# Attention with a maximum pass ahead of the exponentials: 26 heads of lead in place of 32, and the maxima turned and spread later in a group

**Profile.** How to read it: one execution, slowest core, us unless ns; L and a number is a source line. 1 busy time by engine, 2 the same in 40 slices (tenths; PEclk the granted TensorE clock), 3 DMA queues, 4 the chain that set the end, 5 groups by cost and what they waited for, 6 DMA issues and landing times. The chain is left out here.

```text
span 1960.4 us, 27457 instructions
## 1 busy us (share of the span) xinstructions
PE 1593.1 (81%) x7934; PEld 978.5 (50%) x7935; DVE 1289.3 (66%) x2532; ACT 919.4 (47%) x1697; POOL 592.5 (30%) x636
## 2 busy tenths in 40 slices
PE   5869899999997799999975796899983589852980
PEld 3432233333333455666654453799971466651760
DVE  3658778888883158888886698466654577645332
ACT  3543667777775266666652218233321344412430
POOL 5430000000000113333222000666637777201736
PEclk9986999999998899999986898899995899975985
DMA  3442411212211000000000500455563233112785
GB/s 104 153 144 63 139 51 54 66 54 62 59 41 32 1 1 1 22 22 22 22 33 32 236 1 1 138 168 169 170 137 116 83 100 100 33 63 56 187 139 178
DMA packets 103667, 159.47 MB, mean 81 GB/s; under 512 B 17485, under 2 KB 82125, under 8 KB 102861
## 3 DMA queue, kind: packets, MB, share of 16 engines
q1 hardware_dynamic: 84366, 105.77, 16.3%
q0 software_dynamic: 19200, 52.45, 11.3%
HBM read 101.15 MB, written 56.62 MB: 80 GB/s over the span
## 5 line engine op out<-in xcount | busy, mean ns | idle before, releaser
L637 DVE TENSOR_REDUCE arena<-ps 128x1 f32<-128x512 f32 x512 | 322.3, 683 | 75.8 <-PE ps L438 72.7
L596 ACT ACTIVATE arena<-ps 128x512 f32<-128x512 f32 x512 | 293.6, 598 | 113.9 <-PE ps L464 107.4
L1543 POOL DMA_INDIRECT arena<-z_dram,arena x208 | 200.3, 963 | 239.1 <-DVEq L93 137.2
L438 PE MATMUL ps<-arena 96*128 96x512 bf16 x512 | 189.4, 401 | 22.3 <-DMA arena<-split_dram 17.1
L464 PE MATMUL ps<-arena 99*128 99x512 bf16 x512 | 196.3, 388 | 8.5 <-DMA arena<-arena 8.3
L1884 POOL DMA_INDIRECT arena<-y_dram,arena x128 | 130.4, 1019 | 42.9 <-issue 35.7
L1794 PE MATMUL ps<-arena 128*128 128x128 f32 x1152 | 141.9, 276 | 0.0
L474 PE MATMUL ps<-arena 128*32 128x512 f32 x1024 | 138.2, 612 | 0.7 <-ACT arena L596 0.3
L1794 PEld LDWEIGHTS ps<-arena 128*128 128x128 f32 x1152 | 136.0, 193 | 0.1
L1011 PE MATMUL ps<-arena 128*128 128x256 f32 x512 | 115.5, 384 | 12.6 <-ACT arena L1108 12.6
L1560 ACT ACTIVATE arena<-ps 128x512 f32<-128x512 f32 x104 | 62.3, 599 | 126.3 <-PE ps L1553 126.2
(11 more groups left out here) (260 smaller groups left out, 3129.6 us busy)
## 6 DMA issues: line engine op xcount, KB each, us to landing
y_dram<-arena SPq DMA_DIRECT2D x104, 256.0 KB, 2.3
arena<-split_dram SPq DMA_DIRECT2D x384, 64.0 KB, 2.3
split_dram<-arena SPq DMA_DIRECT2D x8, 1536.0 KB, 5.4
z_dram<-arena SPq DMA_DIRECT2D x16, 512.0 KB, 3.0
zT_dram<-arena SPq DMA_DIRECT2D x8, 512.0 KB, 2.6
arena<-zT_dram SPq DMA_DIRECT2D x8, 512.0 KB, 7.4
arena<-in_w_gu SPq DMA_DIRECT2D x1, 4096.0 KB, 19.7
out<-arena SPq DMA_DIRECT2D x16, 256.0 KB, 2.5
```

The costliest lines, as they stand in the source:

```text
L438: pe.matmul(ps[:, i % 3, :], q6[0:SROWS, r, h, qt * P:(qt + 1) * P], k6[0:SROWS, r, h, :], start=True, stop=True).then_inc(s1_done, 1)
L596: act.activation(pT[:, kt % 2, h, :], ps[:, 3 + (g * 16 + c) % 3, :], ACT.Exp).then_inc(exp_done, 1)
L637: dve.tensor_reduce(nmax[:, qt, h:h + 1], ps[:, i % 3, :], AX.X, ALU.max, negate=True).then_inc(max_done, 1)
L1543: pool.indirect_dma_start(out=self.x[:, s, n, :], out_offset=None, in_=self.source, in_offset=bass.IndirectOffsetOnAxis(ap=self.d.tokens[: ...
```

**Starting point.**

- time, median of 3 runs: 1958.84 us (1956.38 to 1959.88)
- profiled execution, its own time: 1962.27 us
- its span: 1960.4 us
- PE busy over the span: 1593.1 us (81%)
- DVE busy: 1289.3 us (66%)
- ACT busy: 919.4 us (47%)
- maximum reductions, L637, DVE: x512, 322.3 us, mean 683 ns
- exponentials, L596, ACT: x512, 293.6 us, mean 598 ns
- first-pass tiles, L438, PE: x512, 189.4 us
- second-pass tiles, L464, PE: x512, 196.3 us

**Reference program.**

```python
q, k, v = jnp.split(qkv, 3, axis=-1)
q = q.reshape(B, S, H, DH)          # 8, 512, 16 heads, 16
k = k.reshape(B, S, H, DH)
v = v.reshape(B, S, H, DH)
scores = jnp.einsum('bqhd,bkhd->bhqk', q, k) / jnp.sqrt(jnp.float32(DH))
attn = jax.nn.softmax(scores, axis=-1)
ctx = jnp.einsum('bhqk,bkhd->bqhd', attn, v).reshape(B, S, D)
attn_out = ctx @ out_proj_w.T + out_proj_b
```

**Patch.** The lead of the maximum pass over the second scores goes from two groups (32 tiles) to 26 tiles. Before the loop, group 1 gets 10 of its 16 first-pass tiles in place of all 16. In the loop the first six places of a group's 16 finish the maxima of group g+1 and the other ten begin those of group g+2. DVE's split follows the tile that ends a group, now the sixth of a step in place of the sixteenth. PE turns the maxima of group g+1 after second-pass tile 10 in place of tile 3, and ACT copies them out after exponential 10 in place of 5. The amount of work is the same.

```diff
--- before.py
+++ after.py
@@ -321,7 +321,7 @@
         free[0] = STAGE1
         W_O = take(KC * D).rearrange("p (k d) -> p k d", k=KC)
         RING = 4
-        AHEAD = 2
+        LEAD = 26
         q6 = take(RING * G4 * S, BF16).rearrange("p (r h t) -> p r h t", r=RING, h=G4)
         k6 = take(RING * G4 * S, BF16).rearrange("p (r h t) -> p r h t", r=RING, h=G4)
         vaug = take(2 * TT * NH * 32).rearrange("p (s t h e) -> p s t h e", s=2, t=TT, h=NH)
@@ -501,7 +501,7 @@
             for n in range(8):
                 maxima(0, 0, n, 1)
             turn_maxima(0, 0, 0)
-            for n in range(8):
+            for n in range((LEAD - 16) // 2):
                 maxima(1, 1, n, 1)
             pe.wait_ge(wo_in, 16)
             pe.wait_ge(k_ones, 1)
@@ -515,10 +515,10 @@
                     before = u > 0 or not first
 
                     def look(first, end):
-
-                        if not last or u + AHEAD < PAIR:
-                            for i in range(first, end):
-                                maximum(g + AHEAD, u + AHEAD, i // 2, i % 2, pair * 2 + (u + AHEAD) // RING + 1)
+                        for j in range(g * 16 + LEAD + first, min(g * 16 + LEAD + end, GROUPS * 16)):
+                            n = j // 16
+                            maximum(n, n % PAIR, j % 16 // 2, j % 2, n // RING + 1)
+
                     scores(g, u, 0, use)
                     look(0, 1)
                     scores(g, u, 1, use)
@@ -530,8 +530,6 @@
                     scores(g, u, 3, use)
                     if before:
                         turn_context(g - 1)
-                    if not (last and u == PAIR - 1):
-                        turn_maxima(g + 1, u + 1, g - NG if project else 0)
                     scores(g, u, 4, use)
                     look(4, 6)
                     scores(g, u, 5, use)
@@ -545,6 +543,8 @@
                     scores(g, u, 9, use)
                     values(g, u, 1, 0)
                     scores(g, u, 10, use)
+                    if not (last and u == PAIR - 1):
+                        turn_maxima(g + 1, u + 1, g - NG if project else 0)
                     look(9, 11)
                     scores(g, u, 11, use)
                     look(11, 12)
@@ -615,7 +615,7 @@
                             keep_context(g - 1)
                         if c == 12 and (u >= NG or not first):
                             keep_tile(g - NG)
-                        if c == 5 and not (last and u == PAIR - 1):
+                        if c == 10 and not (last and u == PAIR - 1):
                             keep_maxima(g + 1, u + 1, pair * 2 + (u - 1) // RING + 1)
 
             step(0, True, False)
@@ -667,25 +667,26 @@
 
             dve.memset(vaug[:, :, :, :, HD:].rearrange("p s t h e -> p (s t h) e"), 1.0).then_inc(ones_ready, 1)
             dve.sem_inc(max_done, 1)
-            for g in range(AHEAD):
-                for n in range(16):
-                    maximum(g, n)
-                split(g, g, first=(g == 0))
+            for n in range(16):
+                maximum(0, n)
+            split(0, 0, first=True)
+            for n in range(LEAD - 16):
+                maximum(1, n)
 
             def step(pair, first, last):
                 for u in range(PAIR):
                     g = pair * PAIR + u
-                    there = not last or u + AHEAD < PAIR
                     before = not (first and u == 0)
                     for n in range(16):
-                        if there:
-                            maximum(g + AHEAD, n)
+                        j = g * 16 + LEAD + n
+                        if j < GROUPS * 16:
+                            maximum(j // 16, j % 16)
+                            if j % 16 == 15:
+                                split(j // 16, j // 16 % PAIR)
                         if n == 0 and (u > NG or not first):
                             residual(g - NG - 1)
                         if n == 3 and before:
                             normed(g - 1, (u - 1) // NG % 2, (u - 1) % NG)
-                    if there:
-                        split(g + AHEAD, u)
 
             step(0, True, False)
             for pair in range(1, B // 2 - 1):
```

**Effect.** The edit hardly moved the run time (-0.42%).

| | before | after |
|---|---|---|
| median | 1959.74 us (1956.38 to 1963.23, 8 runs) | 1951.98 us (1946.14 to 1955.19, 8 runs) |
| span of the profiled execution | 1960.4 us | 1952.9 us |
| after / before | | 0.9958, 95% interval 0.9943 to 0.9974 |

What follows compares the result with a forecast made beforehand. The prediction took PE to bound attention. It summed 3 us won at the start and 1 to 8 us in the groups, likeliest 3 to 4, to a forecast of 1952.5 us, range 1944 to 1960.

Steps and rivals of the forecast that it cites:

- PE sets the pace, and only its own gaps can be won: In attention PE is busy 89.18 of 90 us and a group takes 13.66 us, so only PE's gaps can be won.
- The waits for DVE at the group's head: PE's loads wait 0.61 us at first tiles, 0.46 at values; about 0.3 and 0.1 real, at most 12 us over 29 groups.
- The start gives 3.4 us, and 0.5 to 1 us comes back at the end: Six fewer first-pass tiles ahead of the loop save 3.4 us; the last groups, with fewer such tiles, return 0.5 to 1.
- The late turn costs 0 to 0.5 us a group by maxima that land late: Maxima reach SP about 4 us later, leaving 3.5 to 3.8 us before use: 0 to 0.5 us new waiting in each group.
- The sum for the groups was 1 to 8 us: Gain over attention's groups after the new waiting takes back half or more: 1 to 8 us, likeliest 3 to 4.
- The strongest way to the other side: Last spread lands about 0.7 us or more late in every group: 6 us slower, about 1965 us; chance of slower 0.15.

**Why the prediction was right in its time, and where a step missed.**

It said 1952.5 us, and it was 1951.98. The direction and the main mechanism held; that the time came out within 1 us is luck, since several terms that follow were mis-sized or missing and cancel. The main cause of the measured 0.4% is that DVE's 1 us split no longer stands ahead of the first reductions of a group, less what the late turn that it demands costs. The first part of each group fell from 3.69 to 2.99 us and the rest grew from 9.97 to 10.47 us; over the 24 periods from group 5 to 29 that is 327.89 us down to 323.43 us. Two runs show it: with the turn of the maxima moved late alone the kernel took 1972.63 us, and with the split moved as well, under the old lead of 32 tiles, 1952.60 us, against 1960.04 us for the kernel before.

**PE sets the pace, and only its own gaps can be won.** Held. DVE's idle time was no room for anything by itself: what counted was where in PE's order a reduction ended late.

**The waits for DVE at the group's head are worth 0.4 us of PE, 0.3 at the first tiles and 0.1 at the values.** The larger term held: the pair of first-pass tiles with the wait between them took 0.72 us before and 0.43 after, 0.29 us less. The smaller one missed. The weight loads of the values still wait for DVE's normalisation, 0.43 us in place of 0.46, and the step from the last score tile to the values went from 0.34 to 0.32 us only. What else left the first part is the turn of the maxima, 0.32 us, with a gap of 0.09 us ahead of it; it took nearly the same at its new place (0.33 and 0.09). That the wait of a weight load (0.61 us in the kernel before) is not PE's loss was the right reading. The Trainium skill, "TensorE: Matmul & The Clock Gate", Part 2, Step-by-step, says that weight loads are pulled ahead of matmuls in flight; the trace agrees, with weight loads idle for 0.61 us where the matmuls lost 0.29.

**The start gives 3.4 us, and 0.5 to 1 us comes back at the end.** Held for the lead itself: the stretch to the first second-pass tile fell from 20.79 to 17.21 us, and in the last groups the lead of 26 costs 25.68 us against 24.72 with the lead of 32 and the same turn. Missed was that the late turn costs the last groups a further 1.6 us (23.09 to 24.72).

**The late turn costs 0 to 0.5 us a group by maxima that land late.** This step missed, in place and in kind. In groups 5 to 29 no matmul is late: the projection (0.87 us) stands between, and the maxima land 0.1 us or less before they would cost anything. In groups 1 to 4, which have no projection yet, PE idles 0.78 us a group, and this takes back their whole gain: 39.47 us for three periods became 40.00. The cost in groups 5 to 29 is another one, which I hadn't put in the sum. Before, the turn stood in a hole in which PE would have waited for DVE anyway; with the turn alone moved away the first part stayed as long (3.70 us) and the rest grew by 0.50 us: 0.33 for the turn, 0.09 for the gap ahead of it, and 0.08 for the turn of a context tile that now waits for ACT's copy of the maxima. Moving the split as well then took 0.70 us off the first part, which leaves the 0.20 us that each group gained. With the turn one place earlier, ahead of a values product, a group takes 0.32 us less, and the kernel took 1935.15 us. So the two terms of the sum for the groups were right in total (0.4 less 0.2) through a cost of the size that I gave to a different mechanism.

**The sum for the groups was 1 to 8 us.** Its own terms give a wider one: 0.4 us less 0 to 0.5 us, times 29, is 3 us lost to 12 us won. Measured were 4.5 us won in the periods from group 5 to 29 and 0.5 us lost in those from 1 to 4.

**The strongest way to the other side**, maxima that land 0.7 us late in every group, happened in the first groups only.

**What the sum left out: the clock and one long wait.** In the two profiled executions the full clock came at 179.2 us before and 169.2 us after, with the first tile at 147.58 and 147.90 us. This goes with most of the 2.2 us up to the values of group 0 and the 1.5 us up to those of group 1: with the old start and the late split the clock rose at 171.0 us, its first tile at 145.79, and those two stretches were as short as after (5.31 and 13.34 us). Another 1.7 us lie in the step from group 4 to 5, where PE waits 8.26 us before and 5.59 us after for maxima that are issued behind the weights of the next stage.

Whether this is chance or comes from the change is open. In the three kernels with the split behind the sixth tile the clock rose 4.0, 4.4 and 5.0 us after the first second-pass tile, in the two with the split at the group's end 10.8 and 8.1 us. In those two, PE waits for DVE once in that stretch (0.37 and 0.36 us), and in the other three it doesn't. And without these three stretches the traces give 4.9 us for the change and 2.2 us for the late split with the lead of 32, where the medians moved by 7.8 and 7.4 us (by the intervals, at least 5.1 and 3.5). So a part of the early clock seems to return in other executions, but there is one trace of each kernel, and no run isolates it. The Trainium skill, "TensorE: Matmul & The Clock Gate", Part 1, says that the point of the rise varies between runs of one kernel; no run here can show that, since each kernel has one trace. The other stages differ by up to 8 us among five traces of the same code, so the sum of a trace need not be that of the medians to a microsecond.

**What to carry to other kernels.**

When a fixed instruction order has a hole in which an engine waits, work that stands in the hole is free; move it away and the hole stays, with the work paid elsewhere. So fix the wait (here the other engine's split) and then look for the next free place: in another wait, or right ahead of matmuls that it overlaps with, as the narrow ones did here. A lead counted in tiles instead of whole groups lets a burst on the second engine fall where the first one is busy with something else; with the old lead the same place for the burst took a second buffer, and gave the same period of 13.46 us.

When a result travels by DMA to a place in the same loop, measure the time from issue to use in the shortest iteration, not in the common one: here the groups without a projection were about 0.9 us shorter and paid 0.78 us of waiting each, where the others had 0.1 us or less to spare. And look at what is issued ahead of it on the same queue: the one group whose maxima stood behind the next stage's weights waited 5.6 to 8.3 us.

**What the runs showed of the hardware that I had not expected.**

- Four turning matmuls with 12 columns cost 0.33 us among full-width matmuls, with a gap of about 0.1 us ahead, and about 0.2 us when they stand right ahead of matmuls with 32 columns (1.18 us for both kinds, 1.00 us for the latter alone), which start before the last of them (398.64 and 398.69 us).
- From SP's first issue to PE going on, the four small transfers of the maxima took 3.87 us (201.61 to 205.48), of which the issues are 2.74 us. The Trainium skill, "DMA: Bandwidth & Descriptors", Anatomy of one DMA, puts a fixed cost of about 2.0 us on a transfer on GpSimd's path. These are SP's; with issues of 0.68 us each the last begins at about 203.7 us, and PE goes on 1.8 us later.
- PE stayed at 1.2 GHz for 21 to 32 us from its first tile of attention. Up to the first second-pass tile it issued matmuls at the pace of DVE's reductions (16 tiles in 9.18 us). But in the kernel before it was then busy but for one wait of 0.37 us, with tiles mostly 0.43 us apart, and the clock rose only at 179.2 us, 10.8 us after that first second-pass tile.
- A pause of PE of 5.6 to 8.3 us at about 235 us is followed by a granted clock of 0.50: in the kernel before it is 0.50 over the windows of 246 to 250 us and 0.78 over 250 to 252.
